# Two transformer layers on one core: routing of the first layer moved ahead by half a pair, its tables split over ScalarE and GpSimd, and a third engine for two of five score units

## The edit

In layer 0:

- `scatter0(0, 8)` stands at the end of step 2, not of step 3, and the 32 scatters are grouped 8, 4, 12, 8 around the two `low` calls instead of 8, 8, 8, 8. The counts, the scan, the slots and the weights of the routing stand in the first batch of step 2, not in the second.
- ScalarE makes the key table and the high part of the query table; GpSimd keeps one subtraction on 64 partitions for the low part. ScalarE's second high part stands after the third unit of step 2, and waits for the load of the second query table.

In layer 1, for the first ten of sixteen batches, units 3 and 4 don't go through VectorE's `add_bias`: ScalarE copies the scores out of PSUM (`lift`), GpSimd adds the table in SBUF (`add_table`), and ScalarE takes the exponential. `maxima_out` of the batch after next stands between the two copies of the second batch.

```diff
@@ gpsimd
-            def split_key_table():
-                pool.wait_ge(key_table_in, 32)
-                pool.tensor_copy(key_table, backward(turned_key)).then_inc(table_step, 1)
-            def split_query_table(h2):
-                pool.wait_ge(query_table_in, 32 * (h2 + 1))
-                pool.wait_ge(table_step, 3 * h2 + 1)
-                pool.tensor_copy(query_parts[:, h2], backward(turned_query)).then_inc(table_step, 1)
-                pool.wait_ge(table_step, 3 * h2 + 2)
-                pool.tensor_tensor(turned_query, turned_query, backward(query_parts[:, h2]), ALU.subtract).then_inc(table_step, 1)
-                pool.wait_ge(table_step, 3 * h2 + 3)
-                pool.tensor_copy(query_parts[BLK:P, h2], backward(turned_query[BLK:P])).then_inc(table_step, 1)
-                pool.wait_ge(table_step, 3 * h2 + 4)
+            def lower_query_table(h2):
+                pool.wait_ge(query_high, h2 + 1)
+                pool.wait_ge(lo_done, 2 * h2 + 8)
+                low_half = query_parts[BLK:P, h2]
+                pool.tensor_tensor(low_half, backward(turned_query[BLK:P]), low_half, ALU.subtract).then_inc(query_low, 1)
+                pool.wait_ge(query_low, h2 + 1)
...
                 if s == 1:
-                    split_key_table()
-                    split_query_table(0)
+                    lower_query_table(0)
                 if s == 2:
-                    split_query_table(1)
+                    lower_query_table(1)
+                    scatter0(0, 8)
                 if s == 3:
-                    scatter0(0, 8)
+                    scatter0(8, 12)
                     low(s + 2)
-                    scatter0(8, 16)
+                    scatter0(12, 24)
                 if s == 4:
-                    scatter0(16, 24)
                     low(s + 2)
                     scatter0(24, NT)
...
+            def add_table(n, i):
+                pool.wait_ge(lift_done, lifted_by(n, i))
+                if i == 4:
+                    to = probs[i].rearrange("p (h g c) -> p h g c", h=2, g=4)
+                    table = key_table[:, :, 0:P].rearrange("p (g h) c -> p h g c", h=2)
+                    for h in range(2):
+                        last = pool.tensor_tensor(to[:, h], to[:, h], table[:, h], ALU.add)
+                else:
+                    to = probs[i].rearrange("p (w c) -> p w c", w=2)
+                    for b, at in PAIR_BLOCKS:
+                        width = T - BLK * b
+                        p0 = pair_of(i, 0)
+                        last = pool.tensor_tensor(to[:, :, at:at + width], to[:, :, at:at + width],
+                                                  key_table[:, p0:p0 + 3:2, 0:width], ALU.add)
+                last.then_inc(tabled, 1)
@@ vector
             def add_bias(n, i):
+                if lifted(n, i):
+                    return
...
@@ vector, body of layer 0: step 2
                 finish(1, n - 1)
...
+                if s == 2:
+                    weights0()
+                    places0()
                 clip(n, 2)
+                if s == 2:
+                    slots0()
                 clip(n, 3)
@@ scalar
+            def copy_key_table():
+                act.wait_ge(key_table_in, 32)
+                act.activation(key_table, backward(turned_key), ACT.Copy).then_inc(key_done, 1)
+            def raise_query_table(h2):
+                act.wait_ge(key_done, 1)
+                act.wait_ge(query_table_in, 32 * (h2 + 1))
+                act.activation(query_parts[:, h2], backward(turned_query), ACT.Copy).then_inc(query_high, 1)
...
                 exps(n, 2)
                 if s == 1:
                     turn(6)
+                if s == 2:
+                    raise_query_table(1)
...
+            def lift(n, i):
+                if lifted(n, i):
+                    act.wait_ge(scored, UNITS * n + i + 1)
+                    act.wait_ge(weighed, weighed_by(n - 1, i))
+                    act.activation(probs[i].rearrange("p (a c) -> p a c", a=2), psS[1][:], ACT.Copy).then_inc(lift_done, 1)
...
+                lift(n, 3)
+                lift(n, 4)
                 exps1(n, 3)
...
                 maxima_out(n + 1 - B)
                 exps1(n, 4)
                 for i in range(4):
+                    if i == 3:
+                        lift(n + 1, 3)
+                        if not last:
+                            maxima_out(n + 2 - B)
+                        lift(n + 1, 4)
                     exps1(n + 1, i)
...
-                if not last:
-                    maxima_out(n + 2 - B)
                 exps1(n + 1, 4)
@@ tensor, body of layer 0: step 2
                 score(n, 0)
                 if n:
                     weigh(n - 1, 1)
+                if s == 2:
+                    pe.wait_ge(routing, ONEHOT_AT)
+                    count_tokens(rt[0])
```

More of the change, by code:

```diff
@@ L61 @@
 FIRST_EXPERTS = NS - 3
+LIFTED = 10
 GROUPS = (range(0, 1), range(1, 2), range(2, 4), range(4, NS))
@@ L205, in build @@
         key_table_in, query_table_in, pos_in = sem("key_table_in"), sem("query_table_in"), sem("pos_in")
-        table_step, cap_done, m_in = sem("table_step"), sem("cap_done"), sem("m_in")
+        key_done, query_high, query_low = sem("key_done"), sem("query_high"), sem("query_low")
+        cap_done, m_in = sem("cap_done"), sem("m_in")
         routing, loc_ps, route_exp, comb_done = sem("routing"), sem("loc_ps"), sem("route_exp"), sem("comb_done")
@@ L212, in build @@
         neg_step, lined, bias_added = sem("neg_step"), sem("lined"), sem("bias_added")
+        lift_done, tabled = sem("lift_done"), sem("tabled")
         combined, bias_step = sem("combined"), sem("bias_step")
@@ L242, in weighed_by, with lifted, biased_by, lifted_by @@
             return 3 * n + (1, 1, 2, 2, 3)[i]
+        def lifted(n, i):
+            return i >= 3 and n < B + LIFTED
+        def biased_by(n, i):
+            m = n - B
+            return 3 * min(m, LIFTED) + UNITS * max(m - LIFTED, 0) + i + 1
+        def lifted_by(n, i):
+            return 2 * (n - B) + i - 2
         def pair_of(i, w):
@@ L250, in normal_T, with backward @@
             return XNT[:, step % NS * SC + start:step % NS * SC + start + width]
+        def backward(t):
+            return bass.AP(tensor=t.tensor, offset=t.offset + T - 1, ap=[t.ap[0], [T, PAIRS], [-1, T]])
         def group_of(step):
@@ L386, in body @@
                 if s == 1:
-                    sp.wait_ge(table_step, 4)
+                    sp.wait_ge(query_low, 1)
                     load_table(turned_query, 1, (1, 1), query_table_in)
@@ L508, in _ @@
             power(0)
+            pool.wait_ge(normal_at, 1)
             constant_rows(0)
@@ L518, in _ @@
             low(1)
-            def backward(t):
-                return bass.AP(tensor=t.tensor, offset=t.offset + T - 1, ap=[t.ap[0], [T, PAIRS], [-1, T]])
-            def split_key_table():
-                pool.wait_ge(key_table_in, 32)
-                pool.tensor_copy(key_table, backward(turned_key)).then_inc(table_step, 1)
-            def split_query_table(h2):
-                pool.wait_ge(query_table_in, 32 * (h2 + 1))
-                pool.wait_ge(table_step, 3 * h2 + 1)
-                pool.tensor_copy(query_parts[:, h2], backward(turned_query)).then_inc(table_step, 1)
-                pool.wait_ge(table_step, 3 * h2 + 2)
-                pool.tensor_tensor(turned_query, turned_query, backward(query_parts[:, h2]), ALU.subtract).then_inc(table_step, 1)
-                pool.wait_ge(table_step, 3 * h2 + 3)
-                pool.tensor_copy(query_parts[BLK:P, h2], backward(turned_query[BLK:P])).then_inc(table_step, 1)
-                pool.wait_ge(table_step, 3 * h2 + 4)
+            def lower_query_table(h2):
[4 more added lines that the diff above has]
+                pool.wait_ge(query_low, h2 + 1)
             def scatter0(start, end):
@@ L631, in body1 @@
                     low(s + 2)
-                for step in (2 * at + 3, 2 * at + 4):
+                for u, step in enumerate((2 * at + 3, 2 * at + 4)):
                     if step < NS:
                         power(NS + step)
-                        if step + 2 < NS:
-                            gather0(step + 2)
+                    if lifted(2 * s + u, 3):
+                        add_table(2 * s + u, 3)
+                        add_table(2 * s + u, 4)
+                    if step + 2 < NS:
+                        gather0(step + 2)
                 if at == 5:
@@ L748, in _ @@
             normalise(1)
+            split(0)
+            dve.wait_ge(x_rest, 16)
+            moments_of(2)
+            moments_of(3)
             for u in range(VB):
@@ L774, in _ @@
             last.then_inc(lines_done, 1)
[L775 to L778, removed]
             dve.wait_ge(cap_done, 1)
@@ L923, in body @@
                 clip(n, 4)
-                if s == 2:
-                    weights0()
                 clip(n + 1, 0)
@@ L936, in body @@
                     add_bias0(e + 1)
```

(41 more changed lines are left out.)

## The program it belongs to

```python
# x: (16, 256, 128), 16 heads of 8 channels, 8 experts
xn = layernorm(x)
# layer 0: causal attention with clipped scores; one expert per token, 512 places per expert
scores = clip(einsum('bhtd,bhsd->bhts', q, k) * SCALE, -10, 10) + causal_mask
attn = softmax(scores) @ v @ Wout.T
idx = argmax(softmax(xn @ wg)); locations = cumsum(one_hot(idx)) - one_hot(idx)
mask = one_hot(idx) * (locations < C)                 # C = T // E = 512
moe = gate * (xn[token] @ W[idx].T + b[idx])          # for the tokens that found a place
x = x + attn + moe

xn = layernorm(x)
# layer 1: attention over 38 offsets back, with a bias per head and offset; gated
scores = q @ k[n - offs] * scale + pos_bias           # -inf where the offset reaches before the start
attn = (softmax(scores) @ v) * sigmoid(xn @ Wgate.T + bgate) @ Wout.T + bout
# two experts of eight per token, and a shared one
moe = sum over the top 2 of gw * (gelu(xn @ w1[e] + b1[e]) @ w2[e] + b2[e]) + gelu(xn @ ws1 + bs1) @ ws2 + bs2
x = x + attn + moe
```

## The kernel as it stood

| | |
|---|---|
| median of three runs | 981.44 us |
| the profiled execution | 978.73 us |
| its span on the core | 977.0 us |
| TensorE matmuls, busy | 717.7 us (73%) |
| VectorE, busy | 591.0 us (60%) |
| ScalarE, busy | 359.7 us (37%) |
| GpSimd, busy | 318.4 us (33%) |
| chain that ended last | TensorE 30%, VectorE 25%, GpSimd 14%, issue 10%, DMA 10% |
| mean granted TensorE clock | 0.83 of full speed |
| VectorE's additions of the bias table, units 0 to 3 | 86.3 us in 192 pieces, three to a unit: 1.35 us a unit |
| the same, unit 4 | 1.29 us in two pieces |
| DMA of the maxima into `qs`, once per pair on the chain | 2.2 us |
| GpSimd's table work of layer 0 | 12.5 us from 84.92 us on, 8.7 us from 117.19 us on |
| VectorE's clip of a unit, median | 1.22 us |

### Its profile

The page is one execution under the profiler, slowest core; times in us unless marked ns, Lnnn a source line. Parts: engine busy times, 40 slices in busy tenths (PEclk is TensorE's granted clock), DMA queues, the critical chain, the costliest instruction groups (busy, mean ns, idle before and its releaser), DMA issues.

```text
span 977.0 us, 21738 instructions
## 1 busy us (share of the span) xinstructions
PE 717.7 (73%) x8338; PEld 516.9 (53%) x8338; DVE 591.0 (60%) x1443; ACT 359.7 (37%) x596; POOL 318.4 (33%) x318
## 2 busy tenths in 40 slices
PE   4676658357854768687976767878489999999970
PEld 2354446236622455454654545555368888886640
DVE  6468798536763597978788888888512222221432
ACT  4464435325432244343432323332333333333320
POOL 6237358831264232301010106775000000004775
PEclk9568878779775597878788878788789999999995
DMA  5889938546118434334323224421116666662222
GB/s 143 187 201 232 216 72 196 117 132 145 55 45 194 77 78 103 117 64 135 60 74 66 67 52 112 104 71 40 56 49 193 191 183 190 193 195 69 84 76 72
DMA packets 103565, 114.98 MB, mean 118 GB/s; under 512 B 12014, under 2 KB 90332, under 8 KB 100316
## 3 DMA queue, kind: packets, MB, share of 16 engines
q1 hardware_dynamic: 96060, 97.05, 40.6%
q0 software_dynamic: 7424, 16.79, 6.0%
HBM read 72.47 MB, written 46.18 MB: 121 GB/s over the span
## 4 chain that ended last, share of the span: by engine, by line
PE 30%; DVE 25%; POOL 14%; issue 10%; DMA 10%; SPq 6%; ACT 5%; DVEq 0%; POOLq 0%; ACTq 0%
DVE wide_all L973 6%; POOL tables L648 6%; PE psS L1557 5%; DMA tables<-in_L_ffn_w 4%; PE psN L1988 4%; POOL x_slots L547 4%; DVE granules L981 3%; PE psN L1592 3%; PE psS L1793 3%; PE psS L1799 2%; DMA qs<-mT 2%; PE psA L1509 2%; ACT XN L1259 2%; PE psS L1978 1%; SPq L415 1%
## 5 line engine op out<-in xcount | busy, mean ns | idle before, releaser
L1416 ACT ACTIVATE wide_all<-wide_all 128x1024 f32<-128x1024 f32 x80 | 84.6, 1057 | 203.6 <-DVE wide_all L973 192.8
L1557 PE MATMUL psS<-qs,ks 48*64 48x256 bf16 (+7 forms) x2048 | 119.7, 261 | 46.7 <-DVE wide_all L973 28.7
L1557 PEld LDWEIGHTS psS<-qs,ks 48*64 48x64 bf16 (+1 forms) x2048 | 96.6, 122 | 91.4 <-issue 37.6
L710 DVE SCALAR_TENSOR_TENSOR wide_all<-wide_all,cap 128x1024 f32<-128x1024 f32 x80 | 107.5, 1357 | 57.2 <-ACT wide_all L1304 57.1
L648 POOL DMA_INDIRECT tables<-y_slots,slots_at x64 | 61.1, 955 | 233.3 <-DMA y_slots<-tables 214.1
L981 DVE TENSOR_REDUCE granules<-psS 128x8 f32<-128x512 f32 x160 | 105.9, 685 | 25.1 <-PE psS L1799 23.8
L1592 PE MATMUL psN<-wide_all,vals 128*32 128x192 f32 (+3 forms) x2048 | 106.8, 346 | 16.5 <-DVE wide_all L710 12.6
L1793 PE MATMUL psS<-ks,qs 48*64 48x128 bf16 (+3 forms) x1024 | 74.9, 265 | 49.3 <-DVE granules L981 42.9
L1304 ACT ACTIVATE wide_all<-psS 128x1024 f32<-128x1024 f32 x80 | 81.0, 1022 | 64.8 <-PE psS L1557 63.6
L973 DVE TENSOR_TENSOR wide_all<-psS,tables 128x512 f32<-128x512 f32 (+2 forms) x192 | 86.3, 505 | 27.1 <-PE psS L1557 27.1
L1479 ACT ACTIVATE wide_all<-psS,tables 128x256 f32<-128x256 f32 x160 | 62.8, 474 | 105.8 <-PE psS L1978 56.5
(11 more groups left out here) (239 smaller groups left out, 1053.0 us busy)
## 6 DMA issues: line engine op xcount, KB each, us to landing
tables<-in_L_ffn_w SPq DMA_DIRECT2D x80, 256.0 KB, 3.0
qs<-scr_q SPq DMA_DIRECT2D x32, 384.0 KB, 6.2
ks<-scr_k SPq DMA_DIRECT2D x32, 384.0 KB, 9.5
scr_q<-q_parts SPq DMA_DIRECT2D x32, 192.0 KB
scr_k<-k_parts SPq DMA_DIRECT2D x32, 192.0 KB
tables<-x_slots SPq DMA_DIRECT2D x40, 128.0 KB, 2.2
y_slots<-tables SPq DMA_DIRECT2D x40, 128.0 KB, 2.9
scr_q<-q_parts SPq DMA_DIRECT2D x32, 128.0 KB
```

What stands on the lines that cost most here:

```text
L710: dve.scalar_tensor_tensor(out=to, in0=to, scalar=CLIP_LO, in1=top, op0=ALU.max, op1=ALU.min).then_inc(clipped, 1)
L1416: act.activation(probs[i], probs[i], ACT.Exp).then_inc(exp_done, 1)
L1557: last = pe.matmul(ps[r:r + BLK, w, at:at + width], kb[r:r + rows, p, t0 + BLK * b:t0 + BLK * (b + 1)], qb[r:r + rows, p, t0 + BLK * b:t0 ...
```

## Expected

The prediction took layer 0 as bound by the chain feeding the experts through GpSimd's scatters, and layer 1 by VectorE, busy 34.3 of 40 us. 981.4 - 12 - 4.5 gave about 965 us, 8 times in 10 between 951 and 978.

## Measured

Change in run time: +1.0%.

| | before | after |
|---|---|---|
| median | 982.96 us (980.87 to 987.01, 4 runs) | 993.02 us (992.23 to 994.83, 4 runs) |
| ratio | | 1.010, 95% interval 1.006 to 1.014: slower |
| span of the profiled execution | 977.0 us | 991.0 us |
| TensorE matmuls / VectorE / ScalarE / GpSimd, busy | 717.7 / 591.0 / 359.7 / 318.4 us | 726.2 / 577.0 / 383.6 / 358.8 us |
| chain that ended last: TensorE, VectorE, GpSimd, DMA | 30, 25, 14, 10% | 30, 19, 16, 13% |

VectorE lost 14 us of busy time, and GpSimd and ScalarE gained 40 and 24. The kernel became slower all the same. The profiled execution of the kernel before was one of its quicker ones (978.73 us, where the median of its 28 executions beside the experiments is 984.24), so beside the medians a difference to that profile shows a gain too small, or a loss too large, by about 5 us.

What follows compares the result with a forecast made beforehand.

Steps and rivals of the forecast that it cites:

- The delayed maxima: Layer 1, first batch of each pair: ScalarE's maxima copy waits behind two copies and a GpSimd addition, 1.8 us later, 9 at worst.
- The additions taken off VectorE: Layer 1, units 3 and 4 of ten batches: 26 us of additions leave VectorE, four tenths, 11 us, come back.
- the new serial stage: Layer 1, lifted units: two ScalarE copies and a GpSimd addition, estimated at 2.3 us, ahead of ScalarE's copy of the maxima.
- the strongest rival: ScalarE's stall eats routing's head start; lifted units delay maxima about 1 us a batch: 990 us; slower by over 1%: 0.07.
- Layer 0: Chain feeding the experts: counting and slots half a pair sooner, scatters start and end sooner; gain 11 to 12 us.
- ScalarE's stall for the second query table: Layer 0, middle of step 2: ScalarE waits for the table's load from about 105 to 117 us and projects late.
- the first scatter: Layer 0, GpSimd: the scatters of tokens start near 130 us instead of 136.
- TensorE's wait of 9.8 us behind the scan: Layer 0, routing: this TensorE wait goes in exchange for ScalarE's stall.
- the regrouping of the scatters: Layer 0, GpSimd: 12 scatters instead of 16 between the low parts of steps 5 and 6; last eight end near 184, not 195.5.
- GpSimd holding up VectorE: Layer 1: GpSimd's additions hold up some VectorE operations; counted within the net gain of 3 to 6 us, without its own size.

## Afterwards

### Why the prediction was wrong

The forecast was 965 us, from 12 us gained in layer 0 and 3 to 6 in layer 1; measured was 993.02 us, 1.0% above the kernel before.

- **The main cause.** Lifting units 3 and 4 of ten batches cost about 19 us: with layer 0's new order alone and no unit lifted the kernel took 973.68 us (0.991 of the kernel before), with the lifting 993.02 (1.010). The largest part is one wait. ScalarE runs its instructions in their fixed order, and at the end of a pair its last exponential now waited for GpSimd's addition of 2.5 us, with the normalisation of the next tokens behind it. TensorE needed those tokens for its turn and stood still for 3.27 us, where it had been 1.91 in the kernel before, and then ran at the 1.2 GHz level (granted clock 0.50) for 6.5 us. With only these normalisations moved ahead of the last exponential, at two boundaries between pairs, TensorE stood still for 0.55 us, ran on at 2.4 GHz, and the kernel took 977.86 us (0.994), about 16 us less. The profiles place 11 of these 16 us at the two boundaries, where the change had lost 8; the rest was not located. The same move without lifted units brought about 2 us, inside the intervals. With GpSimd's additions cut to one column 14 us came back.

- **The Trainium skill on the clock.** TensorE: Matmul & The Clock Gate (Part 1: The HAM clock gate) says that TensorE runs at a throttled rate unless recent activity releases it. The trace agrees: granted clock 0.50 after 3.27 us of standing still, 1.00 after 0.55. The kernel before, too, had part of such a boundary at the lower level (0.66 over 5 us, after 1.91 us of standing still): its gate's two matmuls took 2.08 us like those of the changed kernel, against 1.12 with the normalisations moved. So the clock is 1 us or less of the 3.9 us that the change lost at this boundary.

- **The delayed maxima, forecast as 1.8 us in five pairs and 9 in all.** Right in mechanism and size. With ScalarE's copy of the maxima moved ahead of its second copy of scores the kernel took 986.10 us (1.002), 8 us less than the changed one. On top of the moved normalisations the same edit brought only about 3 us, inside the intervals.

- **The additions taken off VectorE, 26 us, of which four tenths were to come back.** This is the step that failed, twice over. First, VectorE's busy time fell by 14.0 us (591.0 to 577.0), not by 26. With no unit lifted it was 590.0 us, and with GpSimd's additions cut to one column 566.1, so lifting took 24 us off it, but GpSimd's additions made other VectorE instructions 11 us longer. Second, nothing of what was freed came back. With the normalisations and the copy of the maxima both moved ahead on ScalarE, and all ten batches lifted, the kernel took 971.84 us, ratio 0.991, which is also the ratio of layer 0's new order with no unit lifted. The freed time turned into waits of VectorE for the scores that TensorE computes ahead of time for the maxima. That VectorE would have waited there anyway, because maxima, scores or tokens of the next batch set the pace, is the reading that fits this; no run isolates it. The waits of VectorE between 335 and 600 us in the kernel before (us in all, times, longest):

```profile
DVE granules L981 <- PE psS L1799: 13.1, 14, 2.9
```

The same with the new order of layer 0 alone and no unit lifted:

```profile
DVE granules L1009 <- PE psS L1859: 10.9, 13, 2.9
```

And in the kernel with both moves, all ten batches lifted:

```profile
DVE granules L1009 <- PE psS L1865: 34.7, 24, 3.2
```

- **What the sum had no term for.** The chain of the tokens (normalise, turn, gate) stood behind the last exponential. The forecast priced the new serial stage only for the one ScalarE instruction behind it that it had looked at. What was left out is what moving the normalisations alone gave back, about 16 us. The forecast named "copy, addition and wait in series" on the path of the maxima, at about 1 us a batch, as the strongest rival, with 990 us, and gave 7% to a kernel slower by over 1%. The measured 993.02 us lies near that 990, but partly by luck: the rival also let layer 0's gain be lost, which it was not, and priced the lifting at 10 us where it cost 19, with the larger part in the tokens' chain.

- **Layer 0, forecast as 11 to 12 us.** The direction was right, and the size fits within the noise: without any lifted unit the new layer 0 is worth about 9 us by its ratio (interval 6 to 13). The way there was another. In the changed kernel's trace the last scatter comes only 5.4 us sooner, and about 2.7 us of this were there at layer 0's first exponential, from the two small moves at the start that the forecast gave nothing. ScalarE's stall for the second query table was forecast from about 105 to 117 us and stood from 101.7 to 114.5; the first scatter was forecast near 130 and came at 129.10, with those 2.7 us in it. TensorE's wait of 9.8 us behind the scan, which was to go in exchange for the stall, fell to 5.1 us, and another of 7.3 us came up behind the stall. The mis-sized term is the regrouping of the scatters, which was to bring the last group to 184. GpSimd waited for no other engine between its first and its last scatter, before or after, and had only gaps of about 0.3 us from one scatter to the next: 59.4 us from start to end before (136.12 to 195.5), 61.0 after (129.10 to 190.1). The order of the pieces on an engine that never waits doesn't move its end; only the earlier start counts, 7.0 us, less 1.6 us because the work between took longer.

- **GpSimd holding up VectorE.** It exists: one piece of the negated maxima took 1.24 us instead of 0.19, a tiny step of the normalisation 1.18 instead of 0.17, and a clip 3.92 instead of 1.22. In layer 1 it isn't the main loss, since the 1.24 us piece is still there in the kernel that gained 16 us. It adds 11 us to VectorE's busy time; how much of the kernel's time that is was not separated from the additions' length. SBUF — State Buffer (Who interferes with whom) in the Trainium skill says that a VectorE instruction with two SBUF inputs contends with a GpSimd instruction that reads SBUF, and one in a 2-port mode contends with GpSimd. The trace agrees for the clip and the 1.24 us piece, which have two such inputs; the 1.18 us step has one, and no row here shows its mode.

### What to carry to other kernels

Before work is moved to an idle engine, list for each engine that now waits for it what stands behind that wait in its fixed order, and who needs that next. Two engines were idle more than half the time here, and the move still cost 19 us, of which 16 were bought back by moving two groups of independent instructions ahead of one waiting exponential. A busy engine's share of the chain is no price for its work: ask of each piece what would end last without it. Ask also what the helper's work does to the engine that it relieves: 11 of the 24 us taken off VectorE came back as longer VectorE instructions. And when an engine never waits over a stretch, only an earlier start or less work ends the stretch sooner.

### What the runs showed of the hardware

- GpSimd adds 128x1024 f32 in SBUF in 2.5 us (two pieces) to 2.65 us (three pieces); VectorE adds the same straight out of PSUM in 1.29 to 1.35 us, and ScalarE copies it out of PSUM in 1.02. The lifted path is thus at least 3.5 us long where it was 1.3.
- GpSimd's subtraction on 64 partitions x 2,048 took 4.58 and 4.88 us, and that on 128 partitions x 2,048 took 4.06 and 4.92: half the partitions saved nothing here. The first writes bf16 and the second f32; no run changes the type alone.
- A VectorE instruction of 0.17 to 0.19 us took 1.18 to 1.24 us when it met one of GpSimd's additions. The hold ended with the piece: three steps in a row took 1.18, 0.91 and 0.38 us beside pieces of 1.27, 1.00 and 0.46 us.
- A clip of 1.22 us beside a GpSimd subtraction ended 1.09 us after it, both times: it ended at 124.30 us where the subtraction ended at 123.22 (before), and at 129.88 where it ended at 128.79 (after).
- A gap of 3.27 us on TensorE was followed by 6.5 us at the granted clock 0.50. At the same boundary in other kernels, a gap of 1.91 us was followed by 0.66 over 5 us (before), and gaps of 1.49 us (GpSimd adds one column) and 0.55 us (normalisations moved) by 1.00 over 5 us. From TensorE's turn to the next batch's first addition the work took 6.15 us after the gap of 3.27, 5.19 after 1.91, and 3.65 after 0.55.
